# The maxima's branch once on TensorE, other steps for the projection's turns in the masked layers, and two of a round's eight masks on GpSimd

### What does this kernel compute?

```python
def _L0_ffn_ref(x, ...):                    # twice; masked attention, then 4 experts
    h = _rms(x, n1_w)
    q, k, v = _rms(heads(wq), qn_w), _rms(heads(wk), kn_w), heads(wv)
    scores = einsum('bhqd,bhkd->bhqk', q, k) * HD ** (-0.5)
    scores = where(tril(ones((T, T), bool)), scores, -inf)
    ao = einsum('bhqk,bhkd->bhqd', softmax(scores), v) ... @ wo.T
    x = x + ao.at[:, :, :M].set(0.0)
    xf = _rms(x, n2_w)
    ...                                     # router over 4 experts, top 2, weighted sum of all four
    return x + moe

def _L0_attn_ref(x, ...):                   # once; rms and rope on q and k, no mask
    attn = softmax(einsum('bhtd,bhsd->bhts', qh, kh) * scale + 1.0)
    return (attn @ vh) ... @ wproj.T

x = x + 0.5 * _L0_ffn_ref(_layernorm(x), ...)
x = x + _L0_attn_ref(_layernorm(x), ...)
x = x + 0.5 * _L0_ffn_ref(_layernorm(x), ...)
```

### Which lines change?

- TensorE reads one flag (either layer's gains are large) and branches once, ahead of the attention: the whole rest of its program is there twice, with `maxima` and without. VectorE keeps its branch in each cycle, on the same single flag.
- In the masked layers the turns lie at steps 2, 6, 9, 11 and not 1, 4, 7, 10, and the twelve pieces of the projection take the first twelve turns of a cycle in another order, ended with its third round. The rest of VectorE's woven work is placed anew (`work_after`, masks of steps 2 and 3 ahead of the first turn's piece, root steps at fixed steps).
- The masks of steps 0 and 11 of each masked round are made by GpSimd with an affine select on `probs`, each up to 4 x 128 columns; the other six stay on VectorE.
- The copy of the normalised rows (`copy_rows`) and the lowest bf16 part of each split (`low`) go from VectorE to GpSimd, and `rest` has two buffers.

```diff
-TURNS = {True: (1, 4, 7, 10), False: (1, 5, 9, 13)}
+TURNS = {True: (2, 6, 9, 11), False: (1, 5, 9, 13)}
+POOL_MASKS = (0, 11)
...
-                        plan.masked[r, n] = len(plan.masked)
+                        masked = plan.masked_by_pool if n in POOL_MASKS else plan.masked
+                        masked[r, n] = len(masked)
...
+IN_MASKED_ROUNDS = (("X", 0), ("Q0", 0), ("Q1", 0), ("V", 0), ("X", 1), ("Q0", 1), ("Q1", 1), ("QT", 0), ("KT", 0), ("V", 1),
+                    ("QT", 1), ("KT", 1))
 def fills_of(cycle):
     fills = {}
     if cycle + 1 < CYCLES and cycle + 1 != B:
         k = cycle + 1
-        fills = {(0, 1): ("X", k, 0), (0, 2): ("Q0", k, 0), (0, 3): ("Q1", k, 0), (1, 0): ("V", k, 0), (1, 1): ("X", k, 1),
-                 (1, 2): ("Q0", k, 1), (1, 3): ("Q1", k, 1), (2, 0): ("V", k, 1), (2, 1): ("QT", k, 0), (2, 2): ("KT", k, 0),
-                 (3, 0): ("QT", k, 1), (3, 1): ("KT", k, 1)}
+        if LAYERS[cycle // B][1]:
+            kinds = [(kind, k, a) for kind, a in IN_MASKED_ROUNDS]
+            fills = {divmod(n, 4): what for n, what in enumerate(kinds)}
+        else:
+            fills = {(0, 1): ("X", k, 0), (0, 2): ("Q0", k, 0), (0, 3): ("Q1", k, 0), (1, 0): ("V", k, 0), (1, 1): ("X", k, 1),
+                     (1, 2): ("Q0", k, 1), (1, 3): ("Q1", k, 1), (2, 0): ("V", k, 1), (2, 1): ("QT", k, 0), (2, 2): ("KT", k, 0),
+                     (3, 0): ("QT", k, 1), (3, 1): ("KT", k, 1)}
...
-                with pe.If(over_limit[0 if causal else 1]):
-                    for signal, value in read:
-                        pe.wait_ge(signal, value)
+                for signal, value in read:
+                    pe.wait_ge(signal, value)
...
-                if diagonal:
+                if (r, n) in plan.masked_by_pool:
+                    pe.wait_ge(s["masked_by_pool"], plan.masked_by_pool[r, n] + 1)
+                elif diagonal:
                     pe.wait_ge(s["masked"], plan.masked[r, n] + 1)
...
-                        if what and what[0] == "KT" and what[2] == 1:
+                        if large and what and what[0] == "KT" and what[2] == 1:
...
-            over_limit.extend(pe.value_load(over[0:1, 0, a:a + 1], min_val=0, max_val=1) for a in range(2))
+            over_limit = pe.value_load(over[0:1, 0:1], min_val=0, max_val=1)
             pe.wait_ge(s["t_free"], len(ALONE))
             pe.wait_ge(cleared, 9)
-            maxima(0)
-            attend(0)
-            end_stage(pe, 1)
-            experts(B - 1)
-            end_stage(pe, 2)
-            attend(1)
-            end_stage(pe, 3)
-            experts(CYCLES - 1)
+            def rest_of(large):
+                del filled[len(ALONE):]
+                if large:
+                    maxima(0)
+                attend(0, large)
+                end_stage(pe, 1)
+                experts(B - 1, large)
+                end_stage(pe, 2)
+                attend(1, large)
+                end_stage(pe, 3)
+                experts(CYCLES - 1)
+            with pe.If(over_limit):
+                rest_of(True)
+            with pe.Else():
+                rest_of(False)
...
-            def roots_at(cycle, r, turn):
+            def roots_at(cycle, r, n):
+                causal = LAYERS[cycle // B][1]
                 k = cycle + 1
-                projects = k < CYCLES and k != B
-                if projects and (r, turn) == (1, 1):
-                    return half_root(k, 0)
-                if projects and (r, turn) == (2, 1):
-                    return half_root(k, 1)
+                if k < CYCLES and k != B and r in (1, 2) and n == (2 if causal else 5):
+                    return half_root(k, r - 1)
                 k = cycle + 2
-                if k < CYCLES and k not in (B, B + 1):
-                    if (r, turn) == (3, 0):
+                if k < CYCLES and k not in (B, B + 1) and r == 3:
+                    if n == (4 if causal else 1):
                         return rows_root(k, "ve")
-                    if LAYERS[k // B][1] and (r, turn) == (3, 2):
+                    if LAYERS[k // B][1] and n == (7 if causal else 9):
                         return rows_root(k, "t3")
                 return None
...
-            def copy_rows(k, a):
-                if not LAYERS[k // B][1]:
-                    return
-                for t in range(TB * (k % B) + G * a, TB * (k % B) + G * (a + 1)):
-                    step(v.tensor_scalar(h0_all[:, t, :], x_all[:, t, :], cl["rstd"][:, t, :], cl["nmr"][:, t, :],
-                                         ALU.mult, ALU.add))
...
+            def split(what):
+                kind, k, a = what
+                w = ("QT", "KT").index(kind)
+                m = 4 * k + 2 * a + w
+                dve.wait_ge(s["t_free"], fill_index[what] + 1)
+                v.tensor_copy(QS[k % 2][:, w, MID, a * GW:(a + 1) * GW], rest[:, m % 2, :]).then_inc(s["split_step"], 1)
...
-                    part = [QS[k % 2][:, w, j, a * GW:(a + 1) * GW] for j in range(3)]
+                    high, left = QS[k % 2][:, w, HI, a * GW:(a + 1) * GW], rest[:, m % 2, :]
                     if k >= 2:
                         dve.wait_ge(written, 16 * WRITES * (k - 1))
+                    if m >= 2:
+                        dve.wait_ge(s["qs_ready"], m - 1)
                     if w == 1 and ffn:
-                        v.tensor_scalar(part[HI], bank, gain_k[:, :], None, ALU.mult).then_inc(s["split_step"], 1)
+                        v.tensor_scalar(high, bank, gain_k[:, :], None, ALU.mult).then_inc(s["split_step"], 1)
                         dve.wait_ge(s["split_step"], 2 * m + 1)
-                        v.scalar_tensor_tensor(rest[:, :], bank, gain_k[:, :], part[HI], ALU.mult,
-                                               ALU.subtract).then_inc(s["t_free"], 1)
+                        v.scalar_tensor_tensor(left, bank, gain_k[:, :], high, ALU.mult, ALU.subtract).then_inc(s["t_free"], 1)
                     else:
-                        v.tensor_copy(part[HI], bank).then_inc(s["split_step"], 1)
+                        v.tensor_copy(high, bank).then_inc(s["split_step"], 1)
                         dve.wait_ge(s["split_step"], 2 * m + 1)
-                        v.tensor_tensor(rest[:, :], bank, part[HI], ALU.subtract).then_inc(s["t_free"], 1)
-                    dve.wait_ge(s["t_free"], n + 1)
-                    v.tensor_copy(part[MID], rest[:, :]).then_inc(s["split_step"], 1)
-                    dve.wait_ge(s["split_step"], 2 * m + 2)
-                    v.tensor_tensor(part[LO], rest[:, :], part[MID], ALU.subtract).then_inc(s["qs_ready"], 1)
+                        v.tensor_tensor(left, bank, high, ALU.subtract).then_inc(s["t_free"], 1)
-                    dve.wait_ge(s["t_free"], n + 1)
-                    v.tensor_copy(part[MID], rest[:, :]).then_inc(s["split_step"], 1)
-                    dve.wait_ge(s["split_step"], 2 * m + 2)
-                    v.tensor_tensor(part[LO], rest[:, :], part[MID], ALU.subtract).then_inc(s["qs_ready"], 1)
...
+            def work_after(cycle, r, turn):
+                causal = LAYERS[cycle // B][1]
+                k = cycle + 1
+                projects = k < CYCLES and k != B
+                what = fills_of(cycle).get((r, turn))
+                if what and what[0] in ("QT", "KT"):
+                    split(what)
+                if projects and not causal:
                     if (r, turn) == (0, 0):
                         normalise(k, 0)
+                    if r in (1, 2) and turn == 0:
+                        reduce_half(k, r - 1)
+                    if r in (1, 2) and turn == 3 and not LAYERS[k // B][1]:
+                        rope_half(k, r - 1)
+                if projects:
                     if (r, turn) == (0, 2):
                         normalise(k, 1)
-                    if (r, turn) == (0, 3):
-                        copy_rows(k, 0)
-                    if (r, turn) == (1, 1):
-                        copy_rows(k, 1)
-                    if (r, turn) == (1, 0):
-                        reduce_half(k, 0)
-                    if (r, turn) == (1, 3) and middle:
-                        rope_half(k, 0)
-                    if (r, turn) == (2, 0):
-                        reduce_half(k, 1)
-                    if (r, turn) == (2, 3) and middle:
-                        rope_half(k, 1)
-                    if (r, turn) == (3, 1):
-                        maxima(k)
+                    if r in (0, 1) and turn == 3 and causal:
+                        reduce_half(k, r)
+                if what and what[0] == "KT" and what[2] == 1:
+                    maxima(k)
                 if (r, turn) == (3, 1) and B <= cycle - 1 < 2 * B:
                     for a in range(2):
                         turn_outputs(cycle - 1, a, a, s["yT_ready"])
                 k = cycle + 2
                 if k < CYCLES and k not in (B, B + 1):
-                    if (r, turn) == (2, 3):
+                    two = LAYERS[k // B][1]
```

(158 more changed lines are left out.)

58 lines of the change are left out of this document (12 added, 46 removed).

### What does the profiler show before the change?

One profiled execution on the slowest core, in us unless ns is written; L12 is line 12 of the kernel. 1 busy time (PEld: TensorE's weight loads), 2 busy tenths in 40 slices (PEclk: granted clock), 3 DMA queues, 4 the chain that ended last, 5 costly groups with the idle time before them and its releaser, 6 DMA issues.

```text
span 1664.0 us, 27377 instructions
## 1 busy us (share of the span) xinstructions
PE 1470.3 (88%) x10368; PEld 547.8 (33%) x10368; DVE 864.7 (52%) x2290; ACT 1277.4 (77%) x1590; POOL 181.1 (11%) x269
## 2 busy tenths in 40 slices
PE   3588888798999998999999999989797979899999
PEld 2122212123666561212222222222221222256666
DVE  6676757444556761342252343336766664455453
ACT  0487878796565547999999999998787879765664
POOL 4010202000000220220220210101010110000000
PEclk8698989898999998999999999999998999999999
DMA  4322232310000012131121131131323133000000
GB/s 155 113 72 85 80 89 64 104 45 1 1 0 1 20 60 67 25 99 45 42 82 46 42 95 33 46 101 45 109 56 100 51 106 85 1 7 14 7 14 13
DMA packets 67603, 92.45 MB, mean 56 GB/s; under 512 B 6128, under 2 KB 43248, under 8 KB 67312
## 3 DMA queue, kind: packets, MB, share of 16 engines
q1 hardware_dynamic: 67440, 90.25, 18.7%
HBM read 48.55 MB, written 41.68 MB: 54 GB/s over the span
## 4 chain that ended last, share of the span: by engine, by line
PE 48%; ACT 21%; issue 14%; DVE 13%; DMA 2%; POOL 1%; SPq 0%; ACTq 0%; DVEq 0%; POOLq 0%
ACT probs L730 20%; PE PS L599 15%; PE PS L529 12%; PE PS L544 7%; PE PS L611 6%; PE PS L448 3%; DVE probs L1063 2%; PE PS L453 1%; DVE oT L1027 1%; DVE QS L977 1%; DVE probs L1060 1%; DVE red L915 1%; PE PS L583 1%; DVE QS L975 1%; DMA q_rows<-QS 1%
## 5 line engine op out<-in xcount | busy, mean ns | idle before, releaser
L730 ACT ACTIVATE probs<-PS 128x1024 f32<-128x1024 f32 (+2 forms) x1152 | 1028.6, 1047 | 129.0 <-PE PS L544 124.1
L529 PE MATMUL PS<-probs,V 128*9 128x512 f32 (+3 forms) x5120 | 602.8, 542 | 68.9 <-DVE probs L1063 34.4
L544 PE MATMUL PS<-EQ,EK 64*128 64x512 bf16 (+3 forms) x2560 | 397.7, 360 | 79.7 <-DMA EK<-k_rows 28.7
L544 PEld LDWEIGHTS PS<-EQ,EK 64*128 64x128 bf16 x2560 | 102.0, 94 | 581.0 <-ACT probs L730 453.0
L764 ACT ACTIVATE probs<-PS 128x512 f32<-128x512 f32 x208 | 122.0, 597 | 144.2 <-PE PS L599 143.7
L1060 DVE TENSOR_TENSOR probs<-probs,seen 128x512 f32<-128x512 f32 (+1 forms) x148 | 93.1, 640 | 164.4 <-ACT probs L730 164.4
L1027 DVE STREAM_TRANSPOSE oT<-PS 128x512 f32<-128x512 f32 x96 | 68.7, 715 | 209.3 <-PE PS L529 209.3
L529 PEld LDWEIGHTS PS<-probs,V 128*9 128x9 f32 x5120 | 78.6, 88 | 246.3 <-issue 156.4
L1411 POOL TENSOR_TENSOR turn_a<-nq 128x256 f32<-128x256 f32 x96 | 58.7, 641 | 802.4 <-DVE nq L953 801.8
L599 PE MATMUL PS<-probs,w_ffn 128*128 128x512 f32 x320 | 145.6, 594 | 0.0
L599 PE MATMUL PS<-QS,w_ffn 128*128 128x512 f32 x288 | 139.9, 614 | 0.0
(11 more groups left out here) (124 smaller groups left out, 966.0 us busy)
## 6 DMA issues: line engine op xcount, KB each, us to landing
EQ<-q_rows SPq DMA_DIRECT2D x96, 224.0 KB
EK<-k_rows SPq DMA_DIRECT2D x96, 224.0 KB
q_rows<-QS SPq DMA_DIRECT2D x24, 384.0 KB, 2.9
k_rows<-QS SPq DMA_DIRECT2D x24, 384.0 KB, 2.9
q_rows<-QS SPq DMA_DIRECT2D x24, 256.0 KB, 2.3
k_rows<-QS SPq DMA_DIRECT2D x24, 256.0 KB, 2.5
q_rows<-QS SPq DMA_DIRECT2D x24, 128.0 KB, 1.8
k_rows<-QS SPq DMA_DIRECT2D x24, 128.0 KB, 1.9
```

What stands on the lines that cost most here:

```text
L529: ins = nc.tensor.matmul(O_sums[BLOCK * h:BLOCK * h + D + 1, off:GW], V[:, k % 2, i, HH * (r % HGS) + h, :], probs[:, slot, col:col + GW - ...
L544: ins = nc.tensor.matmul(PS[:, unit.bank + j, col:col + w], EK[rows_of, r % 2, pair, i * P:(i + 1) * P], EQ[rows_of, r % 2, pair, c * GW + ...
L730: nc.scalar.activation(probs[:, unit.slot:unit.slot + unit.banks, 0:unit.width], PS[:, unit.bank:unit.bank + unit.banks, 0:unit.width], AC ...
```

### What were the times without the change?

| | |
|---|---|
| time, median of 3 | 1664.78 us (1664.51 to 1668.15) |
| the profiled execution | 1666.19 us, its span 1664.0 us, mean granted TensorE clock 0.963 |
| TensorE (PE) busy | 1470.3 us, 88% |
| ScalarE (ACT) busy | 1277.4 us, 77% |
| VectorE (DVE) busy | 864.7 us, 52% |
| GpSimd (POOL) busy | 181.1 us, 11% |
| chain that ended last | PE 48%, ACT 21%, issue 14%, DVE 13%, DMA 2%, POOL 1% |

### What was expected?

The prediction took hand-over losses in the masked stages, with neither TensorE nor ScalarE full, as the bound. Branches 13, unmasked stage 2, experts 2 and late masks 20 summed to 37 us saved: 1628 us, range 1600 to 1654 us.

### What happened to the run time?

New time over old: 0.9424, so faster.

The changed kernel takes 1570.36 us (median, 1565.99 to 1574.86) beside 1666.34 us for the kernel before on the same chip: ratio 0.9424, 95% interval 0.9388 to 0.9461. The forecast was 1628 us, 1600 to 1654 us. The side was right, the size was not: 96 us came back where 37 were counted.

What follows compares the result with a forecast made beforehand.

Steps and rivals of the forecast that it cites:

- The side: Whole kernel: faster by over 0.2% with 0.88, within 0.2% with 0.05, slower with 0.07.
- 37 were counted: Whole kernel: forecast gain of 13 + 2 + 2 + 20 = 37 us.
- neither large engine was full in the masked stages: Masked stages, about 350 us each: of 100 us TensorE busy 85.6, ScalarE 83.2; the rest lost in handing over.
- VectorE's part: Masked cycles: fewer masks, copies and low parts on VectorE and moved turns regain 20 us of late masks.
- 67 us of late masks: Six masked cycles with a projection: TensorE's waits for VectorE's late masks, about 11 us a cycle.
- 33 were counted: Masked stages: 13 us for the branches and 20 us for late masks.
- The branches at 2.8 us in each of six masked cycles: TensorE's branches around the maxima: about 17 us, 13 counted; unmasked stage 2 us and experts 2 us more.
- That GpSimd has room: GpSimd, 10.5 us busy of 100, can take masks; rival: its queued masks delay TensorE, giving 1680 us.
- VectorE's lost quarter of masks: Masked stages: VectorE loses a quarter of its masks, counted within the 20 us from late masks.
- 0.9 was estimated: GpSimd: about 0.9 us for the 512 columns of one mask, from about 0.29 us for 128.

### Why was the prediction wrong in size, though right in side?

**The main cause.** In the masked rounds TensorE and ScalarE starved on hand-overs of VectorE: the masks and the emptied PSUM bank of sums, and, once TensorE's branches no longer gave them time, the projection's last pieces. VectorE works in order, and each hand-over stood behind woven work for the next cycle. Beside it stand TensorE's branches, whose removal is worth 7 us if it comes first and 37 if it comes last. The rest of the change, nearly all of it VectorE's order of work, is then worth 89 or 59 us: the larger part of the 96 either way.

ScalarE's wait for scores fell from 124.1 to 38.3 us, by 85.8 us. Over eleven kernels with different parts of the change in or out, the time goes with that one wait: 113.9 us at 1656.7 us, 85.6 at 1627.4, 60.6 at 1598.1, 38.3 at 1570.4. That wait is where the loss shows; what causes it is shown by the parts put in or taken out. Built up from the kernel before, by ratios times 1666 us: the single branch 7 us; the pieces' new order, with the sums, roots and row statistics that moved with it, 31; masks ahead of the work with the low parts and copies on GpSimd 25; the new steps 24; GpSimd's two masks 9; together 96.

**That neither large engine was full in the masked stages, and that what was missing was lost in handing over: right.** TensorE was busy 283.8 and 288.7 us of 331 and 336 in the two masked stages, and is now at 268.7 of 285 and 278.8 of 296.

**VectorE's part counted as a bit under a third of 67 us of late masks, 20 us: the step that failed.** It priced VectorE's whole part by one kind of wait and then took two thirds off, because TensorE would next meet ScalarE's work. All but the branches brought 89 us (the 96 less the 7 of the branch alone), or 59 if the branches are priced last. Three things went wrong. First, the 67 us came from adding the waits of TensorE's weight loads (22.4 us in 300) and of its matmuls (16.7 us), which wait for the same mask at the same time, as this pause of the kernel before shows:

```profile
1187.85 0.12 PEld L529 LDWEIGHTS PS<-probs,V 128*9 128x9 f32 x8 [1.93 <-DVE probs L1063]
1187.85 0.62 PE L529 MATMUL PS<-probs,V 128*9 128x256 f32 x8 [1.63 <-DVE probs L1063]
```

The matmuls' waits alone, 16.7 us in 3.5 cycles, are 29 us over six; the whole trace of before has 34.4. Second, that wait names only one of the hand-overs, the masks of steps with at most 256 queries (the narrow ones). With a turn's mask made ahead of the woven work, on top of the single branch, the matmuls' waits for narrow masks fell by 31 us, those for the emptied bank of sums rose by 25, and the time fell by 14: the load behind it is what counts, and the line that shows it moves. So a loss of 59 to 89 us stood behind a wait of 34. Third, no ceiling was drawn. ScalarE is what TensorE meets next, and it stood idle 16.8 of 100 us. Over 667 us of masked stages that is an estimate of up to 112 us to be had, for the branches and VectorE's part together, where 33 were counted. The change left it at 95% busy (551.5 of 581 us), 30 us idle where it had been 105 (667 - 561.6).

**The branches at 2.8 us in each of six masked cycles, 17 us in all with what the other stages give: right as a pause, wrong as a price.** Eight pauses of 1.7 to 2.95 us stand in the trace of before. Alone, their removal brought 7 us, since TensorE then waited for the sums (2.2 and 3.7 us) and for keys from HBM (3.3 and 4.8 us) in the same places. Put back into the changed kernel, where no such wait stands in their place, they cost 37 us: of the 44.4 us between the two profiled spans, 24.5 were pauses with nothing released and 14.4 longer busy time of TensorE for the same matmuls. The same part is worth 7 or 37 us, by what else has been mended, so the parts' prices are those of the order in which they are built up.

The Trainium skill, "Runtime: NRT & Kernel Launch", section "Instruction fetch mechanics", has a taken branch out of the fetched pages wait for a fetch of its target before execution goes on. The trace agrees in kind: with the branches put back, 2.59 us passed at one of them with nothing released, and 3.47 us more a few matmuls later. The queue that moves instructions (packets, MB) points the same way. It has 105 packets in both kernels with TensorE's twelve branches, and 84 in all nine with the single one:

```profile
q8 instruction: 105, 1.72, 0.4%
...
q8 instruction: 84, 1.38, 0.4%
```

That the pauses are these fetches is the page's reading; no run here isolates it.

**What the forecast left out: TensorE's clock.** In the kernel before TensorE stood still at a branch from 1276.97 to 1279.91 us, and the 5 us behind it ran at a granted clock of 0.54, near the lower of its two levels (1.2 and 2.4 GHz). The columns are the busy us of PE, PEld, DVE, ACT and POOL, the granted clock, the DMA share and GB/s:

```profile
1280.00:1285.00 5.00, 5.00 (x36) 0.84 (x36) 2.43 (x9) 3.25 (x4) 0.00 (x0) 0.54 0.55 175
```

At all six branches of the masked stages a stretch of 5 us that begins within 1 us of the pause's end shows a granted clock of 0.50 to 0.62; at the two pauses of 1.9 us in the middle stage it shows 1.00. Over the span TensorE's busy time fell by 25.2 us for the same matmuls, a quarter of the 99.7 us between the spans, and the forecast had no term for it. The branches alone, put back, brought 14.4 us of busy time back; what the other 11 come from was not taken apart. The rest of the 99.7 us is idle time of TensorE: its matmuls' waits for narrow masks fell by 34.4 us, the pauses at the branches by 20.0, the waits for keys from HBM by 6.3 and those for the bank of sums by 5.6, and about 8 us are small ones.

**That GpSimd has room: right, and its masks matter little.** TensorE's matmuls waited 0.6 us for them in all and its weight loads 2.4, and with all masks back on VectorE the kernel took 1579.1 us, 9 us more. The forecast counted VectorE's lost quarter of masks towards the late ones, but the two that went (steps 0 and 11) are not among the narrow ones for which TensorE waited (steps 1, 3, 5 and 7). Those came on time by the order of VectorE's work or by turns that no longer lie at steps 1 and 7, either of which was enough: the matmuls' waits for them were 4.4 us with the turns at their old steps and each mask ahead of the woven work, 2.1 us with the new steps and each mask behind it, and 25.9 us with both undone. The row copies and low parts moved to GpSimd brought 1 us, inside the intervals. An affine select of 512 columns took 0.64 us where 0.9 was estimated. The Trainium skill, "GPSIMD Engine Reference", section "Engine selection", has elementwise work of one input on GpSimd at about line rate and of two inputs about twice as slow as on VectorE. The trace agrees roughly: the mask with one input takes 0.64 us on GpSimd beside 0.69 us on VectorE, which reads a second input for it; a split's low part, with two inputs, takes 1.16 us on GpSimd and 0.69 us on VectorE.

### What carries over to other kernels?

When two engines are both at some 85% in a stage, take the idle time of the one that would be full next as the ceiling of the gain, and not a share of the one wait that the profile names: waits for an in-order helper move from line to line as its queue is mended. Order the helper's queue so that what others wait for (masks, emptied banks) comes ahead of what nobody needs yet, and spread the rest over steps with few hand-overs. A pause of the large engine has no price of its own: measure it in the kernel as it will be, since it may be hidden now and cost its full length, and the clock behind it, later.

### What did the runs show of the hardware?

- A branch over a long body stopped TensorE for 1.7 to 2.95 us in the kernel before. With the branches put back into the changed kernel a second pause of 2.9 and 3.5 us with nothing released followed within 4 us at two of three branches of one stage; why only there was not tried.
- Behind such pauses eight matmuls of 512 columns took 1.90 us and not 1.05, at a granted clock of 0.50 and 1.00.
- VectorE's narrow masks took 0.75 us in the mean in the changed kernel (GpSimd 20% busy), and 0.69 in the kernel before (11%) and in the changed one with the low parts and row copies back on VectorE (15%). Its wide masks did not grow longer (0.69 beside 0.71 us before). Four normalising steps of VectorE in the changed kernel took 1.12 us while GpSimd stood idle and 2.35 us beside its squares (the timeline of VectorE):

```profile
1205.53 1.12 DVE L922 TENSOR_SCALAR hn<-x_all,mean,hr 128x128 f32<-128x128 f32 x4
...
1222.47 2.35 DVE L922 TENSOR_SCALAR hn<-x_all,mean,hr 128x128 f32<-128x128 f32 x4
```

The timeline of GpSimd at the second of them:

```profile
1222.04 2.70 POOL L1441 TENSOR_TENSOR turn_a<-nq 128x256 f32<-128x256 f32 x4 [7.07 <-DVE nq L976]
```
